# Splitting the adjacency loads by columns over two DMA queues, and storing the output behind them

### What is the reference?

```
h  = max(layernorm(x), 0)              # x: 8192 x 64, float32
Ax = adj @ h                           # adj: 8192 x 8192, float32, 268 MB
outer = 0.01 * sum(h * Ax, axis=1)     # one number for each row
out = x + (1 - 0.1 * h - outer)
```

### What does the change do?

SyncE's queue now loads columns 0 to 4095 of every row tile (`load_a`) and ScalarE's queue columns 4096 to 8191 (`load_b`), 2 MB each. SyncE issues its half when VectorE has used the first three pieces of the slot, ScalarE its half when VectorE has used all six, between the laying of weights and `finish`. ScalarE's first load of adj comes after its first square root. x comes in eight loads of 256 KB, four on each queue. Only the last row tile is cut: into two loads on SyncE's queue and three on ScalarE's. The stores of out stand behind all loads on SyncE's queue, and the row tile before the last and the last are stored by ScalarE.

```diff
-            with sp.Fori(1, NB - 1) as b:
-                for r in range(R):
-                    slot_used(b, r, NP)
-                    load(b, r)
-            for r in range(R):
-                if r < NB - 1:
-
-                    sp.wait_ge(out_ready, (r + 1) * R)
-                    sp.dma_start(out_v[:, r, :], base[:, r, :]).then_inc(stored, 16)
-                slot_used(NB - 1, r, NP)
-                for j, (c, w) in enumerate(TAIL_LOADS[r]):
-                    sp.dma_start(adj_rows[:, r % SLOTS, c:c + w],
-                                 adj_v[NB - 1, r, :, c:c + w]).then_inc(piece_loaded[r % SLOTS][j], 16)
+            def load_a(b, r):
+                sp.dma_start(adj_rows[:, r % SLOTS, 0:HC], adj_v[b, r, :, 0:HC]).then_inc(a_loaded[r % SLOTS], 16)
+
+            def a_used(b, r):
+
+                sp.wait_ge(gram_used, (b * RB + (r // SLOTS - 1)) * RP + (r % SLOTS * NP + NP // 2))
...
+            with sp.Fori(1, NB - 1) as b:
                 for r in range(R):
+                    a_used(b, r)
+                    load_a(b, r)
+            for r in range(R - 1):
+                a_used(NB - 1, r)
+                load_a(NB - 1, r)
+            a_used(NB - 1, R - 1)
+            for c, w in LAST_A:
+                sp.dma_start(adj_rows[:, SLOTS - 1, c:c + w], adj_v[NB - 1, R - 1, :, c:c + w]).then_inc(last_loaded[c], 16)
...
+            for b in range(NB - 1):
+                sp.wait_ge(out_ready, (b + 1) * R)
+                sp.dma_start(out_v[:, b, :], base[:, b, :]).then_inc(stored, 16)
...
+            for q in range(NQ):
+                act.dma_start(base[:, q * QB + 1, :], x_v[:, q * QB + 1, :]).then_inc(x_loaded[q], 16)
+
+            def load_b(b, r):
+                act.dma_start(adj_rows[:, r % SLOTS, HC:N], adj_v[b, r, :, HC:N]).then_inc(b_loaded[r % SLOTS], 16)
...
             root(0)
+            for r in range(SLOTS):
+                load_b(0, r)
...
+            def last_but_one(b, r):
...
+                elif r + 2 < R:
+                    row_tile_used(b, r - 2)
+                    load_b(b, r + 2)
+                    finish(b, r - 2)
```

More of the change, by code:

```diff
@@ L53, in gnn_layer @@
     PIECES = [piece_columns(u)[1] for u in range(NP)]
[L54 to L59, removed]
+    LAST_A = [(0, PIECES[0] + PIECES[1]), (PIECES[0] + PIECES[1], PIECES[2])]
+    LAST_B = [piece_columns(u) for u in range(NP // 2, NP)]
     x_v = x.rearrange("(b p r) d -> p b (r d)", p=P, r=R)
@@ L86, in gnn_layer @@
         partial = sb("partial", [P, NT, NP], fp32)
-        last_partial = sb("last_partial", [P, len(LAST)], fp32)
-        unread = sb("unread", [P, len(LAST)], fp32)
+        unread = sb("unread", [P, NP], fp32)
         outer = sb("outer", [P, R], fp32)
@@ L100, in gnn_layer @@
         x_loaded = [sem(f"x_loaded{q}") for q in range(NQ)]
-        adj_loaded = [sem(f"adj_loaded{s}") for s in range(SLOTS)]
-        piece_loaded = [[sem(f"piece_loaded{k}_{j}") for j in range(max(len(TAIL[k]), len(TAIL[k + SLOTS])))]
-                        for k in range(SLOTS)]
+        a_loaded = [sem(f"a_loaded{s}") for s in range(SLOTS)]
+        b_loaded = [sem(f"b_loaded{s}") for s in range(SLOTS)]
+        last_loaded = {c: sem(f"last_loaded{c}") for c, _ in LAST_A + LAST_B}
         ident_zeroed = sem("ident_zeroed")
@@ L139, in _ @@
+            def a_used(b, r):
+                sp.wait_ge(gram_used, (b * RB + (r // SLOTS - 1)) * RP + (r % SLOTS * NP + NP // 2))
             for q in range(NQ):
-                sp.dma_start(base[:, q * QB:(q + 1) * QB, :], x_v[:, q * QB:(q + 1) * QB, :]).then_inc(x_loaded[q], 16)
+                sp.dma_start(base[:, q * QB, :], x_v[:, q * QB, :]).then_inc(x_loaded[q], 16)
             for r in range(SLOTS):
-                load(0, r)
+                load_a(0, r)
             for r in range(SLOTS, R):
-                slot_used(0, r, NP // 2)
@@ L146, in _ @@
-                load(0, r, 0, HC)
-                slot_used(0, r, NP)
-                load(0, r, HC, N)
+                a_used(0, r)
+                load_a(0, r)
             with sp.Fori(1, NB - 1) as b:
                 for r in range(R):
-                    slot_used(b, r, NP)
-                    load(b, r)
-            for r in range(R):
-                if r < NB - 1:
-                    sp.wait_ge(out_ready, (r + 1) * R)
-                    sp.dma_start(out_v[:, r, :], base[:, r, :]).then_inc(stored, 16)
-                slot_used(NB - 1, r, NP)
-                for j, (c, w) in enumerate(TAIL_LOADS[r]):
-                    sp.dma_start(adj_rows[:, r % SLOTS, c:c + w],
-                                 adj_v[NB - 1, r, :, c:c + w]).then_inc(piece_loaded[r % SLOTS][j], 16)
+                    a_used(b, r)
+                    load_a(b, r)
@@ new lines, in _ @@
+            for r in range(R - 1):
[7 more added lines that the diff above has]
+                sp.dma_start(out_v[:, b, :], base[:, b, :]).then_inc(stored, 16)
+            for first, end in ((0, R - 4), (R - 4, R - 2)):
+                sp.wait_ge(out_ready, NT - R + end)
+                sp.dma_start(out_v[:, NB - 1, first * D:end * D],
+                             base[:, NB - 1, first * D:end * D]).then_inc(stored, 16)
@@ L193, in centre @@
                 x_q = base[:, q * QB:(q + 1) * QB, :].rearrange("p b (r d) -> p (b r) d", r=R)
-                dve.wait_ge(x_loaded[q], 16)
+                dve.wait_ge(x_loaded[q], 32)
                 chain(nc.vector.reduce_sum(total[:, q, :], x_q, AX.X))
@@ L244, in sum_row_tile @@
                 for u in range(NP):
+                    if u == 0:
+                        dve.wait_ge(a_loaded[k], i * 16 + 16)
+                    if u == NP // 2:
+                        dve.wait_ge(b_loaded[k], i * 16 + 16)
                     dve.wait_ge(gram_ready, i * RP + (k * NP + u + 1))
@@ L247, in sum_row_tile @@
                     sum_columns(k, c, w, partial[:, i * SLOTS + k, u:u + 1]).then_inc(gram_used, 1)
[L249 to L252, removed]
+            with dve.Fori(0, NI - 1) as i:
                 for k in range(SLOTS):
-                    dve.wait_ge(adj_loaded[k], i * 16 + 32)
                     sum_row_tile(i, k)
[L258 to L272, removed]
+            for k in range(SLOTS - 1):
+                sum_row_tile(NI - 1, k)
+            for u in range(NP):
+                c, w = piece_columns(u)
+                if c in last_loaded:
+                    dve.wait_ge(last_loaded[c], 16)
                 dve.wait_ge(gram_ready, (NT - 1) * NP + u + 1)
-                sum_columns(SLOTS - 1, c, w, last_partial[:, i:i + 1]).then_inc(gram_used, 1)
-            dve.wait_ge(gram_used, (NT - 1) * NP + len(LAST))
+                sum_columns(SLOTS - 1, c, w, partial[:, NT - 1, u:u + 1]).then_inc(gram_used, 1)
+            dve.wait_ge(gram_used, NT * NP)
             dve.wait_ge(out_ready, NT)
             y = base[:, NB - 1, (R - 1) * D:R * D]
-            last_sum = last_partial[:, len(LAST) - 1:len(LAST)].to_broadcast([P, D])
+            last_sum = partial[:, NT - 1, NP - 1:NP].to_broadcast([P, D])
             nc.vector.tensor_tensor(y, last_sum, y, ALU.add).then_inc(last_ready, 1)
@@ L393, in _, with row_tile_used @@
             lay_weights(0, 1)
+            def row_tile_used(b, r):
+                act.wait_ge(gram_used, b * (R * NP) + (r + 1) * NP)
             def finish(b, r):
-                act.wait_ge(gram_used, b * (R * NP) + (r + 1) * NP)
                 nc.scalar.activation(unread[:, 0:NP], partial[:, b * R + r, :], ACT.Copy,
@@ L409, in next_weights @@
                 lay_weights(b, r)
+            def last_but_one(b, r):
+                if r < 2:
+                    row_tile_used(b - 1, r + R - 2)
+                    load_b(b, r + 2)
+                    finish(b - 1, r + R - 2)
+                elif r + 2 < R:
+                    row_tile_used(b, r - 2)
+                    load_b(b, r + 2)
+                    finish(b, r - 2)
+                else:
+                    row_tile_used(b, r - 2)
+                    load_b(b + 1, r + 2 - R)
+                    finish(b, r - 2)
             for r in range(1, R):
@@ L415, in _ @@
                     next_weights(0, r)
-                if r >= 2:
-                    finish(0, r - 2)
+                    last_but_one(0, r)
             act.wait_ge(base_ready, NQ)
-            with act.Fori(1, NB) as b:
+            with act.Fori(1, NB - 1) as b:
                 for r in range(R):
                     next_weights(b, r)
[L422 to L427, removed]
+                    last_but_one(b, r)
+            for r in range(R - 3):
+                next_weights(NB - 1, r)
+                last_but_one(NB - 1, r)
+            next_weights(NB - 1, R - 3)
+            row_tile_used(NB - 1, R - 5)
+            for c, w in LAST_B:
+                act.dma_start(adj_rows[:, SLOTS - 1, c:c + w], adj_v[NB - 1, R - 1, :, c:c + w]).then_inc(last_loaded[c], 16)
+            finish(NB - 1, R - 5)
```

(16 more changed lines are left out.)

### Where does the old version spend its time?

The page is one execution under the profiler, slowest core; times in us unless marked ns, Lnnn a source line. Parts: engine busy times, 40 slices in busy tenths (PEclk is TensorE's granted clock), DMA queues, the critical chain, the costliest instruction groups (busy, mean ns, idle before and its releaser), DMA issues.

```text
span 643.3 us, 7290 instructions
## 1 busy us (share of the span) xinstructions
PE 552.3 (86%) x2112; PEld 375.1 (58%) x2112; DVE 609.6 (95%) x824; ACT 141.9 (22%) x411; POOL 14.5 (2%) x14
## 2 busy tenths in 40 slices
PE   0699999999999988988988988988988988889984
PEld 0566666666666655655655655655655655556653
DVE  7999999999999999999999999999999999999997
ACT  3442212222122212212212212212212212212211
POOL 0071000000000000000000000000000000000000
PEclk9799999999999999999999999999999999999999
DMA  8999999999999999999999999999999999999996
GB/s 355 444 415 432 428 432 442 426 430 428 442 426 432 426 442 428 432 426 440 430 432 426 440 430 432 424 442 430 432 424 440 432 432 424 431 429 422 428 416 237
DMA packets 15207, 272.71 MB, mean 424 GB/s; under 512 B 1888, under 2 KB 2016, under 8 KB 5856
## 3 DMA queue, kind: packets, MB, share of 16 engines
q1 hardware_dynamic: 14768, 272.37, 99.0%
q10 hardware_dynamic: 432, 0.26, 0.1%
HBM read 270.53 MB, written 2.10 MB: 424 GB/s over the span
## 4 chain that ended last, share of the span: by engine, by line
PE 67%; DMA 13%; DVE 12%; issue 7%; DVEq 1%; SPq 0%; ACT 0%
PE gram L289 66%; DMA adj_rows<-adj 12%; DVE adj_rows L240 9%; PE gram L301 1%; DVEq L240 1%; DVE total L195 1%; DVE squares L201 1%; DMA base<-x 1%; DVE h L196 0%; SPq L160 0%; DVE h L214 0%; ACT hT L363 0%; DVE hilo L224 0%; DVEq L245 0%; DVE hilo L223 0%
## 5 line engine op out<-in xcount | busy, mean ns | idle before, releaser
L240 DVE SCALAR_TENSOR_TENSOR adj_rows<-adj_rows,gram 128x1536 f32<-128x1536 f32 (+2 forms) x387 | 578.8, 1561 | 26.7 <-PE gram L289 22.0
L289 PE MATMUL gram<-hT,weights 128*128 128x512 f32 x2048 | 541.5, 407 | 62.5 <-DVE adj_rows L240 59.7
L289 PEld LDWEIGHTS gram<-hT,weights 128*128 128x128 f32 x2048 | 365.5, 188 | 237.5 <-DVE adj_rows L240 166.7
L367 ACT CAST weights<-hT 128x128 fp32r (+1 forms) x64 | 27.4, 429 | 348.7 <-PE gram L289 348.6
L397 ACT ACTIVATE unread<-partial 128x6 f32 (+1 forms) x63 | 13.1, 208 | 111.5 <-DVE adj_rows L240 111.5
L240 DVE DVE_READ_ACCUMULATOR adj_rows<-adj_rows,gram (+1 forms) x387 | 31.8, 82 | 0.0
L301 PE MATMUL gram<-ident,hilo 128*128 128x128 f32 x64 | 11.7, 348 | 21.7 <-DVE hilo L224 21.1
L368 ACT CAST weights<-hT 64x128 fp32r (+1 forms) x64 | 28.8, 450 | 0.8
L369 ACT CAST weights<-hT 64x128 fp32r (+1 forms) x64 | 28.5, 445 | 0.7
L401 ACT ACTIVATE base<-base,outer (+1 forms) x63 | 22.0, 349 | 7.2
L301 PEld LDWEIGHTS gram<-ident,hilo 128*128 128x128 f32 x64 | 9.7, 182 | 23.6 <-issue 18.1
(11 more groups left out here) (19 smaller groups left out, 8.1 us busy)
## 6 DMA issues: line engine op xcount, KB each, us to landing
adj_rows<-adj SPq DMA_DIRECT2D x53, 4096.0 KB, 29.4
adj_rows<-adj SPq DMA_DIRECT2D x14, 2048.0 KB, 15.8
adj_rows<-adj SPq DMA_DIRECT2D x7, 768.0 KB, 23.0
adj_rows<-adj SPq DMA_DIRECT2D x4, 1280.0 KB, 30.3
adj_rows<-adj SPq DMA_DIRECT2D x2, 1536.0 KB, 27.1
base<-x SPq DMA_DIRECT2D x4, 512.0 KB, 5.3
out<-base SPq DMA_DIRECT2D x7, 256.0 KB, 30.6
adj_rows<-adj SPq DMA_DIRECT2D x3, 512.0 KB, 23.9
```

The source lines that it names most:

```text
L240: return nc.vector.scalar_tensor_tensor(out=a, in0=a, scalar=-R_CONST, in1=products, op0=ALU.mult, op1=ALU.mult, accum_out=accum)
L289: ins = nc.tensor.matmul(out_j, weights[:, k % 2, s, :], hT[:, c + j:c + j + BANK], start=(s == 0), stop=(s == 1))
L367: nc.scalar.copy(weights[:, r % 2, 0, :], rows[:, b, r, :])
```

### What were the times without the change?

| what | value |
|---|---|
| time, median of 3 runs | 645.16 us (644.64 to 645.46) |
| the profiled execution: its time, its span | 645.38 us, 643.3 us |
| VectorE busy | 609.6 us, 95% of the span |
| TensorE matmuls busy | 552.3 us, 86% |
| ScalarE busy | 141.9 us, 22% |
| moved by DMA | 272.71 MB, mean 424 GB/s |
| SyncE's queue (q1) | 99.0% of the 16 DMA engines' span |

### Did it help?

New time over old: 1.0034, so close to no change.

The kernel after took 647.59 us (median of six runs), the kernel before 645.30 us on the same chip: a ratio of 1.0034, with a 95% interval of 1.0024 to 1.0044. It is slower by about 2.3 us: inside the predicted range of 636 to 650 us, but the other way.

A forecast was written before the change was run, and what follows sets the result against it. The prediction took the DMA engines to bound the kernel nearly from start to end. It summed 645.2 - 2.5 (stores) - 1 (fewer small pieces) + 0.5 (coarser cut) to about 642 us, with 8 chances in 10 for 636 to 650 us.

The forecast's parts named there:

- the two queues draw the same total rate as one: Whole kernel: both queues share the same DMA engines at the same total rate, 432 GB/s; no gain or loss counted.
- strongest way to the other side: Loads: 2 MB with half the contiguous row, from two queues, draw 1.5% less; adds 9.5 us, about 651 us; slower 0.25.
- the coarser cut of the last row tile costs VectorE 0.5 to 1 us: End: VectorE has more left when the last piece lands, 0.5 to 1 us taken off the gain.
- fewer small pieces near the end give 1 us: Near the end: 419 GB/s comes nearer to 432, 3% of some 30 us, or 1 us gained.
- the stores behind the loads give 2 to 3 us: End: seven 256 KB stores ahead of the last loads cost 4.2 us; 2 to 3 us of it gained.
- the start stays as it was: Start: set by VectorE's and TensorE's work on x, it keeps its length.

The follow-up runs named there:

- run 1217: No follow-up run: 1217 ns is the time of one contiguous 32 KB run (piece of a row) on a DMA engine in the kernel before.

### Why was the prediction wrong?

The prediction was 642 us, faster by 3; it came out at 647.6, slower by 2.3. That lies inside the stated range of 636 to 650 us, but the direction was wrong. The main cause is that the change added two costs of about 3 us each, shorter runs (the contiguous pieces of a row that a DMA engine moves one at a time) and the order in which two queues land, and its one gain, the stores behind the loads, brought 2.7 us. Three kernels stand between before and after, each with the steps so far:

| kernel | us | step | VectorE's last instruction ends at |
|---|---|---|---|
| before | 644.9 to 645.3 | | 641.4 us |
| stores behind the loads, one queue | 642.2 | -2.7 | 636.9 us |
| and the end cut as coarsely as after | 641.7 | -0.5, within the intervals | 637.0 us |
| and halves all through, x over two queues, adj still on one | 644.6 | +2.9 | 641.1 us |
| and the second halves on ScalarE's queue: the kernel after | 647.6 | +3.0 | 643.8 us |

The kernel before differed by 0.4 us between the sessions, so a step is good to about that. The last column is from one profiled execution of each.

**That the two queues draw the same total rate as one** was expected, and the rate stood in the sum with no loss; this failed. The kernel was bound by the DMA engines, as the prediction said, and so every loss of rate counts. The rate from 100 to 500 us fell from 432 to 428 GB/s. It was not the second queue: 2 MB halves on one queue drew 428 GB/s too, and made the kernel before 4.0 us slower, while whole row tiles alternating over two queues drew 431 to 432. It was the run: a 16 KB run takes 615 ns and a 32 KB run 1217 ns, so the same row in two halves costs 12 ns more on its engine, and an engine has eight such rows in each row tile. The prediction named this as its strongest way to the other side, guessed 1.5% where 0.9% was lost, and held a slower kernel for only a quarter likely.

**That the coarser cut of the last row tile costs VectorE 0.5 to 1 us** failed, in size and in kind. Cut as coarsely on one queue, the end cost nothing: VectorE ended at 637.0 us instead of 636.9. What cost 3.0 us was the second queue. The engines serve both queues, so they load first halves of the next row tile while VectorE waits for the second half of this one. The last but one second half reached VectorE at 629.98 us with two queues and at 627.22 us with one, at the same rate of 428 GB/s. VectorE has 1.5 row tiles to do from there, 13.6 us without a gap in either kernel, so these 2.8 us went straight to the end. The prediction looked at when the last byte lands; what counted was when an earlier half lands, plus VectorE's work after it.

**That fewer small pieces near the end give 1 us** was not seen as a gain of its own. The rate did rise, from 419 to 429 GB/s between 610 and 620 us, but on one queue the coarser cut brought 0.5 us, within the intervals.

**That the stores behind the loads give 2 to 3 us** held in size: by themselves, on one queue, they gave 2.7 us. The reason given for not counting all of the 4.2 us that these bytes cost was that ScalarE's half ends later and still shares the engines with them. That is not what the runs show, since with one queue there is no such half. There VectorE ended 4.5 us earlier, and the last store, with the others still under way beside it, then took 2.9 us to land instead of 1.5. So the agreement is partly luck. The price of stores that stand ahead also depends on the loads: in the kernel with halves, putting them back ahead cost 4.3 us on one queue and 11.2 us on two.

**That the start stays as it was** held: VectorE gets its first x at 4.31 us after and 4.08 us before.

The Trainium skill's "DMA: Bandwidth & Descriptors" says in "Issuing engines are not separate DMA queues" that loads issued by several engines run on the same 16 DMA engines and interleave, and save only the issuing time. The runs agree: 432 GB/s from one queue and 431 to 432 from two, with equal runs.

### What carries over to other kernels?

Where the DMA engines are full, a second queue brings no bytes, and it loads what is wanted later beside what is wanted now; keep such a stream on one queue in the order of use, with the longest contiguous runs that the buffer allows. Ask of every landing near the end how much work without a wait follows it: the largest sum of landing and work after it sets the end, and it need not be the last load's. Stores that nobody waits for go behind the loads, if they are through before the last store of all; with that alone, and coarse cuts, one queue gave 641.7 us here.

### What did the runs show of the hardware?

- A run's price has a fixed part: 615 ns for 16 KB against 1217 ns for 32 KB, 12 ns more for the same bytes, 0.9% of the rate of a full set of DMA engines. An estimate from these two, 12 ns and 37.7 ns for each KB, gives 87 ns for a run of 2 KB; the packet records of the kernel after have 86 to 88 ns on the mean.
- Two queues share the engines by runs, not by bytes. With 16 KB runs on one queue and 12 KB and 4 KB runs on the other the shares were 64% and 37%; a store of 256 KB in 2 KB runs took 5.5 us beside 16 KB runs. That an engine takes one run of each in turn agrees with the sums of packet times for both, and with the order of the packets: 98 to 99% of the steps from one packet to the next go over to the other queue. The Trainium skill's "DMA: Bandwidth & Descriptors", section "Queues, rings and completion order", says that each engine goes round the queues packet by packet, and gives a packet as typically some 9 to 17 descriptors. The runs here agree with the going round, but the turn passes on after each single contiguous run. The price was large: putting seven small stores ahead of the loads cost 11.2 us on two queues and 4.3 us on one.
- An engine that issues loads can be held up by its queue: ScalarE's three issues took 1.30 us, and 12.11 us once some nine loads stood open (counted from the issues and landings in that trace). How many loads or runs a queue holds was not tried.
